# Feed-forward inner loop: the first product of the next block is issued ahead of the second product of this block

## The chip, the cores and the metric

The kernel runs on one core of one Trainium2 chip. The metric is the time of one execution on the device in microseconds (us), median over runs. The engines of the core are named as in the profile: PE (matrix unit) with PEld (its weight loads), DVE (vector), ACT (scalar), POOL (GpSimd) and SP (it only issues transfers here).

## The reference

The input is 2048 tokens of width 256 (8 sequences of 256). They are normalised once, and three things are summed: the input, a state-space mixer of the normalised tokens, and a feed-forward stack of the normalised tokens. The change is in the feed-forward stack:

```
for i in range(6):
    h = gelu(x @ W1[i].T + B1[i])          # 256 -> 1024, exact gelu
    x = h @ W2[i].T + B2[i] + x            # 1024 -> 256
    if i < 5:
        x = layernorm(x) * LN_G[i] + LN_B[i]
out = input + mixer(xn) + x
```

All matrices are float32. The kernel gets its precision from three products of split operands: high part by high part, high by low, and low by high.

## The kernel before

The program has three stages, one after the other: `prepare` (layer norm, projections, about the first 77 us), `mlp` (the feed-forward stack, about 77 to 647 us) and `mix` (the mixer, the rest). Each stage is a block of its own, in which every engine runs its own list of instructions in order, and semaphores join them. `mlp` also carries some work for the later mixer in the gaps of ACT, DVE, POOL and SP: it splits the mixer's weights (L1508 to L1518 on ACT, L1367 on POOL) and prepares its decay tiles (L1636 on DVE, L1524 on ACT, `times_g` L1373 on POOL).

In `mlp` the tokens are 4 blocks of 512 (`NB`), the 1024 hidden rows are 8 tiles of 128 (`KH`), and there are 6 layers (`NL`). All engines walk the same 192 slots: slot m belongs to layer l, block b and hidden tile j. I write layer.block, so 2.1 is block 1 of layer 2. What the engines do in a slot:

- PE: `second_product(l, b, j)` adds hidden tile j of this block to the block's output, 12 matmuls of 256 columns into two banks of PSUM (`rows2`). `first_product` of the same j for the next block (or for block 0 of the next layer) makes a new hidden tile, 6 matmuls of 512 columns, into one of four banks (`p1`, `HB = 4`). In slots j = 2 and j = 5 PE also makes the four `transposes` of one half of the block before; for j = 2 they wait for `norm_done` (L1436).
- ACT: `hidden_tile` runs gelu in place on the hidden tile (L1479), then rounds it to the high part `hhi` (L1483). The second step waits for `second_done` of the tile's old contents, eight tiles earlier (L1482).
- DVE: `h_lo` makes the low part (L1568), two slots behind ACT. It is also what frees the bank of `p1`: `first_product` waits for the low part of the tile four earlier (`hlo_done`, L1428).
- At j = 0 DVE takes the finished output of the block before: `sums` (L1580) waits for its eighth second product, `variances` follows (L1587, L1591, L1593), and then `x_lo` and `h_lo`. POOL turns the variance into an inverse deviation (`inverse_deviation`, L1352). At j = 1 DVE applies it in `normalised`, four instructions (L1598), which wait for POOL's `rstd_done`. Then come two `h_lo`. PE's transposes of slot j = 2 wait for `normalised`; `x_full` (L1607) on DVE and `x_hi` (L1490) on ACT make from them the input of the next layer.
- POOL, behind L1352 in its own order: a low part of mixer weights (L1367), `times_g` (L1373), in block 2 a low part of the next layer's W1 (L1342), another low part of mixer weights (L1367), and then `residual` (L1361, L1363), which waits for `normalised`. Which of these a block has is set by hand, in `WEIGHT_SLOTS` and `UNIT_SLOTS`.
- The second product of tile 0 of a block waits until `sums` has read the output banks (L1450): two of the four sums for the first bank, all four for the other.

The last layer makes no layer norm (`last_sums` L1624 adds straight into the result), and its last block has only second products. Ahead of slot 0, PE makes the eight first products of block 0 of layer 0.

Of the kernel before, what the change touches and what calls it, by code (L numbers as in the profile page):

```python
# [508 lines left out]
def project(pe, dst, w_hi, w_lo, xhi, xlo, b):  # L509

    cols = slice(b * BLK, (b + 1) * BLK)
    passes = [(w, x, k) for k in range(KD) for w, x in ((w_hi, xhi), (w_hi, xlo), (w_lo, xhi))]
    for i, (w, x, k) in enumerate(passes):
        last = pe.matmul(dst, w[:, k, :], x[:, k, cols], start=(i == 0), stop=(i == len(passes) - 1))  # L514
    return last
# [19 lines left out]
def wait_past(eng, sem, count):  # L535

    if not (isinstance(count, int) and count <= 0):
        eng.wait_ge(sem, count)
# [572 lines left out]
def mlp(nc, hidden, dram, w1, w2, b2, ln_g, ln_b, ln_cols, w_xz, w_out, ident, xhi, xlo,  # L1111
        gmat, tokpar, first, tiled):

    with ExitStack() as ctx:
# [82 lines left out]
        def slots(step):  # L1197

            for m in range(NL * NB * KH):
                n, j = m // KH, m % KH  # L1200
                step(m, n // NB, n % NB, j)
# [23 lines left out]
        def before(l, b):  # L1225

            if b == 0:
                return (l - 1, NB - 1) if l else None
            return (l, b - 1) if l < NL - 1 else None
# [190 lines left out]
        @block.tensor  # L1420
        def _(pe):
            def first_product(l, b, j):
                n = NB * l + b
                if b == 0 and l:
                    pe.wait_ge(w1_split, KH * l + j + 1)
                if j == 0 and l:
                    pe.wait_ge(xlo_done, KD * (n - NB + 1))
                wait_past(pe, hlo_done, KH * n + j - HB + 1)  # L1428
                hj = slice(j * P, (j + 1) * P)
                project(pe, p1[j % HB][:], w1hi[:, :, hj], w1lo[:, :, hj], xhi, xlo,  # L1430
                        b).then_inc(first_done, 1)

            def transposes(l, b, k):
                n = NB * l + b
                if k == 0:
                    pe.wait_ge(norm_done, TPB * (n + 1))  # L1436
                wait_past(pe, xlo_done, KD * n + k)
                for t in range(TPB):
                    last = pe.transpose(p3[:, t * P:(t + 1) * P],
                                        u[:, b % 2, t, k * P:(k + 1) * P], ident[:])  # L1440
                last.then_inc(tr_done, 1)

            def second_product(l, b, j):
                n = NB * l + b
                if b == 0:
                    pe.wait_ge(w2_split, KH * l + j + 1)
                pe.wait_ge(hlo_done, KH * n + j + 1)
                for t in range(TPB):
                    if j == 0 and t % 2 == 0:
                        wait_past(pe, u_done, TPB * (n - 1) + t + 2)  # L1450
                    dst = rows2[t]
                    k = slice(t * P, (t + 1) * P)
                    pe.matmul(dst, hhi[:, j, k], w2hi[:, j, :], start=(j == 0 and t % 2 == 0), stop=False)  # L1453
                    pe.matmul(dst, hhi[:, j, k], w2lo[:, j, :], start=False, stop=False)  # L1454
                    last = pe.matmul(dst, hlo[:, j, k], w2hi[:, j, :], start=False,  # L1455
                                     stop=(j == KH - 1 and t % 2 == 1))
                last.then_inc(second_done, 1)

            for j in range(KH):
                first_product(0, 0, j)  # L1460

            def step(m, l, b, j):
                second_product(l, b, j)
                if b < NB - 1:
                    first_product(l, b + 1, j)
                elif l < NL - 1:
                    first_product(l + 1, 0, j)
                if j in (2, 5) and before(l, b):
                    transposes(*before(l, b), (j - 2) // 3)

            slots(step)

        @block.scalar
# [253 lines left out]
```

## Time and profile before

| | |
|---|---|
| Median of 3 runs | 1471.48 us (1471.33 to 1472.62) |
| Profiled execution | 1472.52 us |
| Its span, first to last instruction | 1470.7 us |
| Mean granted clock of PE over the span | 0.986 |
| PE busy | 1406.1 us (96% of the span) |
| PEld busy | 1194.4 us (81%) |
| DVE busy | 1171.6 us (80%) |
| ACT busy | 1180.1 us (80%) |
| POOL busy | 1076.0 us (73%) |
| Chain that ended last | PE 52% of the span, DVE 2%, ACT 1% |

Busy time is the union of an engine's instructions, and idle time of an engine that isn't the bottleneck costs nothing. In the rows, a line number is that of the kernel file, and "x4" means four like instructions merged into one row, whose time is from the start of the first to the end of the last. Behind a row may stand, in square brackets, how long the engine was idle before it and what released it. The ends of matmuls are modelled, so distances between starts are the better measure on PE.

### The profile page before, as it was taken

The numbers are of one execution on the slowest core, as the hardware profiler recorded it, in microseconds if no ns is written. First come the engines' busy times: TensorE is split into PE (matmuls) and PEld (weight loads), VectorE is DVE, ScalarE is ACT, GpSimd is POOL, SyncE is SP. The second block draws the span as 40 slices with busy tenths as digits, with TensorE's granted clock in tenths as the row PEclk, the third lists the DMA queues.
The fourth block names the chain that finished last, engine by engine and source line by source line (L and its number), as shares of the span: only waits on it lengthen the run. The fifth ranks groups of instructions, "written<-read, shape, count | busy, mean of one in ns | idle before, by whom it ended". The sixth has DMA issues, their size and how long they took to land.

```text
span 1470.7 us, 27134 instructions
## 1 busy us (share of the span) xinstructions
PE 1406.1 (96%) x9432; PEld 1194.4 (81%) x9432; DVE 1171.6 (80%) x2366; ACT 1180.1 (80%) x1973; POOL 1076.0 (73%) x754
## 2 busy tenths in 40 slices
PE   6689999999999999967999999999999999999996
PEld 5579989899888898965888888788888888888885
DVE  6937787787787877328898898989898989898985
ACT  5669888798887888528888888888888888888882
POOL 2547767768686777216788888879787978798886
PEclk9799999999999999989999999999999999999999
DMA  5059575373764754444343443434443534254534
GB/s 168 15 180 291 182 237 190 130 242 135 207 206 140 240 162 148 162 165 146 101 130 120 115 137 125 142 104 148 118 148 97 155 109 158 94 159 108 154 82 139
DMA packets 120088, 220.17 MB, mean 150 GB/s; under 512 B 20176, under 2 KB 40912, under 8 KB 118352
## 3 DMA queue, kind: packets, MB, share of 16 engines
q1 hardware_dynamic: 119952, 218.44, 47.3%
q8 instruction: 75, 1.23, 0.3%
q14 instruction: 61, 0.50, 0.1%
HBM read 157.57 MB, written 60.82 MB: 148 GB/s over the span
## 4 chain that ended last, share of the span: by engine, by line
PE 52%; DVE 2%; ACT 1%; DMA 0%; issue 0%; SPq 0%; DVEq 0%; ACTq 0%
PE mix_pab L514 23%; PE mix_py L801 12%; PE mix_pt L779 5%; PE mix_po L819 4%; PE mix_po L820 4%; PE mix_po L821 4%; DVE mix_xt L530 1%; DMA mix_srow<-cs_rows 0%; DVE mix_acc L1070 0%; DVE xt L530 0%; PE mix_pt L832 0%; DVE mix_acc L1058 0%; DVE mix_py L1029 0%; DVE mix_dec L1014 0%; ACT xt L879 0%
## 5 line engine op out<-in xcount | busy, mean ns | idle before, releaser
L709 POOL TENSOR_TENSOR mix_dec<-mix_dec,gmat 128x768 f32<-128x768 f32 x192 | 353.0, 1854 | 131.0 <-ACT mix_dec L907 71.7
L1014 DVE SCALAR_TENSOR_TENSOR mix_dec<-mix_srow,tokpar,mix_floor 128x128 f32<-128x128 f32 (+1 forms) x768 | 236.4, 373 | 7.6 <-DMA mix_srow<-cs_rows 7.6
L1453 PE MATMUL mlp_p<-mlp_w2hi,mlp_hhi 128*128 128x256 f32 x768 | 219.3, 286 | 1.2 <-DVE mlp_u L1580 1.2
L514 PE MATMUL mix_pab<-xhi,mix_whi 128*128 128x512 f32 x496 | 204.6, 412 | 15.1 <-DMA mix_wlo<-w_split 11.6
L1455 PE MATMUL mlp_p<-mlp_w2hi,mlp_hlo 128*128 128x256 f32 x768 | 217.0, 283 | 0.0
L1454 PE MATMUL mlp_p<-mlp_w2lo,mlp_hhi 128*128 128x256 f32 x768 | 216.5, 282 | 0.0
L1479 ACT ACTIVATE mlp_p<-mlp_p,mlp_b1c 128x512 f32<-128x512 f32 x192 | 127.5, 664 | 94.9 <-PE mlp_p L514 94.5
L514 PE MATMUL mix_pab<-xhi,mix_wlo 128*128 128x512 f32 x496 | 196.8, 397 | 0.0
L514 PE MATMUL mix_pab<-xlo,mix_whi 128*128 128x512 f32 x496 | 196.6, 396 | 0.0
L1568 DVE TENSOR_TENSOR mlp_hlo<-mlp_p,mlp_hhi 128x512 fp32r<-128x512 f32 x192 | 128.6, 682 | 80.7 <-ACT mlp_hhi L1483 80.7
L801 PE MATMUL mix_py<-mix_dec,mix_xtok 128*64 128x256 f32 (+1 forms) x2048 | 188.6, 331 | 3.3 <-ACT mix_xtok L938 2.7
L801 PEld LDWEIGHTS mix_py<-mix_dec,mix_xtok 128*64 128x64 f32 x2048 | 127.8, 137 | 62.5 <-issue 17.0
L699 POOL TENSOR_TENSOR mix_glo<-mix_yg,mix_ghi 128x512 fp32r<-128x512 f32 x128 | 164.3, 1295 | 5.2 <-ACT mix_ghi L948 5.2
L717 POOL TENSOR_TENSOR mix_sqacc<-mix_sqacc,mix_sq 128x512 f32<-128x512 f32 x124 | 159.3, 1297 | 2.6 <-ACT mix_sq L929 2.6
L1373 POOL TENSOR_TENSOR mlp_unit<-mlp_unit,gmat 128x768 f32<-128x768 f32 x64 | 118.3, 1856 | 54.2 <-ACT mlp_unit L1524 54.2
L514 PE MATMUL mlp_p<-xhi,w1hi 128*128 128x512 f32 x384 | 152.2, 396 | 4.8 <-DVE mlp_hlo L1568 3.9
L514 PE MATMUL mlp_p<-xhi,w1lo 128*128 128x512 f32 x384 | 152.6, 397 | 0.0
L1453 PEld LDWEIGHTS mlp_p<-mlp_w2hi,mlp_hhi 128*128 128x128 f32 x768 | 144.6, 188 | 9.7 <-POOL mlp_w2lo L1347 3.2
L514 PE MATMUL mlp_p<-xlo,w1hi 128*128 128x512 f32 x384 | 152.0, 396 | 0.0
L530 DVE SCALAR_TENSOR_TENSOR xt<-mix_pab,mix_conv,xt 128x1020 f32<-128x1020 f32 (+2 forms) x90 | 114.7, 1274 | 45.2 <-ACT xt L879 40.4
L530 DVE SCALAR_TENSOR_TENSOR mix_xt<-mix_pab,mix_conv,mix_xt 128x1020 f32<-128x1020 f32 (+2 forms) x96 | 122.3, 1274 | 35.0 <-ACT mix_xt L879 29.9
L1454 PEld LDWEIGHTS mlp_p<-mlp_w2lo,mlp_hhi 128*128 128x128 f32 x768 | 144.8, 188 | 6.3
(147 smaller groups left out, 3765.8 us busy)
## 6 DMA issues: line engine op xcount, KB each, us to landing
mix_srow<-cs_rows SPq DMA_DIRECT2D x192, 256.0 KB, 4.8
dec_units<-mlp_unit SPq DMA_DIRECT2D x64, 384.0 KB, 4.0
mix_dec<-dec_units SPq DMA_DIRECT2D x32, 768.0 KB, 8.0
mlp_srow<-cs_rows SPq DMA_DIRECT2D x64, 256.0 KB, 6.2
mlp_wraw<-w_xz SPq DMA_DIRECT2D x31, 256.0 KB, 3.2
w_split<-mlp_bhi SPq DMA_DIRECT2D x31, 256.0 KB, 2.1
w_split<-mlp_wraw SPq DMA_DIRECT2D x31, 256.0 KB, 2.5
mix_whi<-w_split SPq DMA_DIRECT2D x31, 256.0 KB, 4.7
```

The costliest lines, as they stand in the source:

```text
L514: last = pe.matmul(dst, w[:, k, :], x[:, k, cols], start=(i == 0), stop=(i == len(passes) - 1))
L530: return dve.scalar_tensor_tensor(d[:, :, k:SEQ], s[:, :, 0:SEQ - k], weight, d[:, :, k:SEQ], ALU.mult, ALU.add)
L699: pool.tensor_tensor(glo[:, t.par, cols(b)], yg[:, b, :], ghi[:, t.par, cols(b)].bitcast(F32), ALU.subtract).then_inc(glo_done, 1)
L709: pool.tensor_tensor(d, d, g, ALU.mult).then_inc(g_done, 1)
L717: pool.tensor_tensor(sqacc[:, cols(b)], sqacc[:, cols(b)], sq[:, b % 2, :], ALU.add).then_inc(sq_added, 1)
L801: last = pe.matmul(py[b % 2][hp, i], xtok[:, b % 2, 2 * s + j, hp], ring(c, b)[:, s, h, m], start=(j == 0), stop=(j == 1))
L1014: last = dve.scalar_tensor_tensor(ring(c, b)[:, s, h, k], srow[:, b, h, i], tokpar[:, tile, HPT * c + h:HPT * c + h + 1], floor[:, 0:1].br ...
L1453: pe.matmul(dst, hhi[:, j, k], w2hi[:, j, :], start=(j == 0 and t % 2 == 0), stop=False)
L1454: pe.matmul(dst, hhi[:, j, k], w2lo[:, j, :], start=False, stop=False)
L1455: last = pe.matmul(dst, hlo[:, j, k], w2hi[:, j, :], start=False, stop=(j == KH - 1 and t % 2 == 1))
L1479: act.activation(p1[j % HB][:], p1[j % HB][:], ACT.Gelu, bias=b1c[:, j:j + 1]).then_inc(gelu_done, 1)
L1568: dve.tensor_tensor(hlo[:, j, :], p1[j % HB][:], hhi[:, j, :].bitcast(F32), ALU.subtract).then_inc(hlo_done, 1)
```

## The change

Inside the slot loop of PE the two products change places. The transposes stay at the end of the slot. No instruction is added or taken away, and the lists of the other engines stay as they are.

```diff
             def step(m, l, b, j):
-                second_product(l, b, j)
                 if b < NB - 1:
                     first_product(l, b + 1, j)
                 elif l < NL - 1:
                     first_product(l + 1, 0, j)
+                second_product(l, b, j)
                 if j in (2, 5) and before(l, b):
                     transposes(*before(l, b), (j - 2) // 3)
```

## Rows read from the trace of the kernel before

**Rows 1.** Windows: busy us per engine (count), PE clock, DMA share, GB/s.
```profile
90.00:650.00 560.00, 554.31 (x3585) 499.45 (x3583) 401.94 (x882) 442.59 (x683) 376.34 (x270) 1.00 0.58 187
```

**Rows 2.** Timeline of PE, slots 1 and 2 of block 2.1: start us, us, engine, line.
```profile
310.00 0.40 PE L514 MATMUL mlp_p<-xhi,w1hi 128*128 128x512 f32 x1
...
311.40 0.28 PE L1453 MATMUL mlp_p<-mlp_w2hi,mlp_hhi 128*128 128x256 f32 x1
...
312.82 0.40 PE L514 MATMUL mlp_p<-xhi,w1hi 128*128 128x512 f32 x1
...
314.22 0.60 PE L1439 MATMUL mlp_p<-ident,mlp_u 128*128 128x128 f32 x4
314.58 0.37 PE L1453 MATMUL mlp_p<-mlp_w2hi,mlp_hhi 128*128 128x256 f32 x1
314.78 0.28 PE L1454 MATMUL mlp_p<-mlp_w2lo,mlp_hhi 128*128 128x256 f32 x1
```

**Rows 3.** Timeline of DVE at the start of block 2.1.
```profile
304.65 1.42 DVE L1580 TENSOR_TENSOR mlp_u<-mlp_p,mlp_res 128x256 f32<-128x256 f32 x4 [1.37 <-PE mlp_p L1455]
...
309.68 4.42 DVE L1598 TENSOR_SCALAR mlp_u<-mlp_u,mlp_mv,mlp_rstd 128x256 f32<-128x256 f32 x4
314.03 1.27 DVE L1568 TENSOR_TENSOR mlp_hlo<-mlp_p,mlp_hhi 128x512 fp32r<-128x512 f32 x2
```

**Rows 4.** Timeline of POOL at the start of block 2.1.
```profile
308.19 1.02 POOL L1352 TENSOR_TENSOR mlp_rstd<-mlp_vare,mlp_mhalf 128x4 f32<-128x4 f32 x1 [0.82 <-DVE mlp_vare L1593]
309.18 1.29 POOL L1367 TENSOR_TENSOR mlp_wraw<-mlp_wraw,mlp_bhi 128x512 fp32r<-128x512 f32 x1
310.43 1.89 POOL L1373 TENSOR_TENSOR mlp_unit<-mlp_unit,gmat 128x768 f32<-128x768 f32 x1
312.29 1.34 POOL L1367 TENSOR_TENSOR mlp_oraw<-mlp_oraw,mlp_bhi 128x512 fp32r<-128x512 f32 x1
```

**Rows 5.** Timeline of PE and DVE in block 2.2.
```profile
337.67 0.60 PE L1439 MATMUL mlp_p<-ident,mlp_u 128*128 128x128 f32 x4
...
333.16 3.44 DVE L1598 TENSOR_SCALAR mlp_u<-mlp_u,mlp_mv,mlp_rstd 128x256 f32<-128x256 f32 x4
```

**Rows 6.** Timeline of POOL in block 2.2.
```profile
331.65 1.02 POOL L1352 TENSOR_TENSOR mlp_rstd<-mlp_vare,mlp_mhalf 128x4 f32<-128x4 f32 x1 [0.90 <-DVE mlp_vare L1593]
...
333.89 1.90 POOL L1373 TENSOR_TENSOR mlp_unit<-mlp_unit,gmat 128x768 f32<-128x768 f32 x1
336.64 0.74 POOL L1342 TENSOR_TENSOR w1lo<-w1raw,w1hi 128x256 fp32r<-128x256 f32 x1 [0.85 <-ACT w1hi L1495]
337.34 1.29 POOL L1367 TENSOR_TENSOR mlp_oraw<-mlp_oraw,mlp_bhi 128x512 fp32r<-128x512 f32 x1
```

**Rows 7.** Timeline of DVE and POOL at the start of block 2.3.
```profile
354.86 1.52 DVE L1593 TENSOR_SCALAR mlp_vare<-mlp_mv 128x4 f32<-128x4 f32 x1
...
354.50 1.86 POOL L1373 TENSOR_TENSOR mlp_unit<-mlp_unit,gmat 128x768 f32<-128x768 f32 x1
```

**Rows 8.** Timeline before block 3.0 (PE, DVE), then before block 2.0 (PE).
```profile
374.75 0.40 PE L514 MATMUL mlp_p<-xhi,w1hi 128*128 128x512 f32 x1
...
375.65 1.41 DVE L1580 TENSOR_TENSOR mlp_u<-mlp_p,mlp_res 128x256 f32<-128x256 f32 x4
...
281.57 0.40 PE L514 MATMUL mlp_p<-xhi,w1lo 128*128 128x512 f32 x1
282.21 0.36 PE L1453 MATMUL mlp_p<-mlp_w2hi,mlp_hhi 128*128 128x256 f32 x1 [0.24 <-DVE mlp_u L1580]
```

**Rows 9.** Timeline of PE and DVE where the last block begins.
```profile
632.55 0.40 PE L514 MATMUL mlp_p<-xhi,w1hi 128*128 128x512 f32 x1
...
632.82 1.42 DVE L1624 TENSOR_TENSOR mlp_res<-mlp_p,mlp_res 128x256 f32<-128x256 f32 x4 [2.31 <-PE mlp_p L1455]
```

**Rows 10.** Timeline of PE in the mixer, and a window around it.
```profile
676.46 0.50 PE L514 MATMUL mix_pab<-xhi,mix_whi 128*128 128x512 f32 x1 [1.67 <-DVE mix_xt L530]
...
663.00:680.00 17.00, 12.61 (x87) 9.33 (x88) 15.25 (x28) 12.27 (x22) 10.90 (x7) 1.00 0.54 158
```

## The prediction, made before the change was run

> **What bounds the kernel now.** I read the page first, for the busy shares, then the windows over the feed-forward stage. There PE is busy for 554.31 of 560 us at full clock, and every other engine has gaps [rows 1]. So in this stage PE's own instructions set the time, and a change in their order can matter only in two ways: by a wait that PE gets or loses, or by what it costs to go from one kind of matmul to another. Then I read the timeline of PE for the length of a slot: six matmuls of the first product take 311.40 - 310.00 = 1.40 us, twelve of the second 312.82 - 311.40 = 1.42 us, together 2.82, and a group of transposes adds 314.58 - 314.22 = 0.36 [rows 2]. Last I read DVE and POOL where a block's output is finished, since the layer norm of that output has to be back before the transposes of slot 2.
>
> **The change, part by part.** Nothing is added: 1152 matmuls of the first product, 2304 of the second and 160 transposes stay, and no other engine's list and no transfer moves. What moves is, within each slot, the end of the second product: from 1.42 into the slot to 2.82, that is 1.40 later. The end of the first product comes 1.42 earlier.
>
> *Who gains nothing.* Gelu may start earlier, but the high part waits for the second product of its slot, which now ends with the slot. Before, ACT had gelu and the rounding both to do after the slot's end, and now the rounding alone. ACT is never later than before, and as PE doesn't wait for it in this stage, this is worth 0.
>
> *Who is later: `sums`.* In block 2.1 `sums` begins at 304.65, having waited 1.37 for the second product [rows 3]; it will begin 1.40 later. Everything up to the variance follows directly, POOL's L1352 waits for the variance (idle for 0.82 before it, so it has no slack either) and ends at 309.21 + 1.40 = 310.61 [rows 4]. Behind it POOL runs three instructions without a gap, 309.18 to 313.63, and they move along to 310.58 to 315.03. The four `normalised` last 4.42 us, from 309.68 to 314.10 [rows 3]. That is far more than four free ones: the first three each end just behind an instruction of POOL, and only the fourth runs alone, 314.10 - 313.63 = 0.47 behind POOL's last. In block 2.2 two run alone, and the end is 336.60 - 335.79 = 0.81 behind POOL's L1373 [rows 5, 6]. By the difference a free one takes 0.34, and a caught one ends 0.13 behind POOL's instruction. The end of `normalised` is thus set by POOL, and it moves with POOL: 315.03 + 0.47 = 315.50.
>
> *Block x.1.* The transposes start at 314.22 [rows 2], 0.12 after `normalised`. PE is there at 312.82 + 1.40 = 314.22 in any case, in the new order too, as the slot holds the same matmuls. So all slack is used up today. New start: 315.50 + 0.12 = 315.62, a wait of 1.40. The next thing on PE is now a first product, which needs the low part made right behind `normalised`: its end is today 314.03 + about 0.68 = 314.71 [rows 3], then 316.11, with 0.05 for the semaphore 316.16, where PE is ready at 315.62 + 0.36 = 315.98. That is 0.18 more. Before, a second product stood here, which didn't need it. Together **1.58**.
>
> *Block x.2.* Today the slack is 337.67 - 336.60 = 1.07, less 0.12 for the semaphore [rows 5]. L1352 ends at 331.65 + 1.02 + 1.40 = 334.07, L1373 at 335.79 + 1.40 = 337.19 [rows 6]. Today POOL is then idle for 0.85, as L1342 waits for ACT, and two `normalised` slip through. ACT is not later than before, so at 337.15 L1342 is ready at once, and runs to 337.89, with L1367 behind it to 339.14. So the third `normalised` is caught by L1342 and the fourth by L1367: end 339.14 + 0.13 = 339.27, transposes at 339.39, a wait of 1.72; with 0.18 for the low part, **1.90**. If the two were not caught, the end would be 337.19 + 0.81 = 338.00, the transposes at 338.12, and the sum 0.45 + 0.18 = **0.63**. I take 1.90, since in block 2.1 POOL's back-to-back instructions caught three of three.
>
> The Trainium skill (page "SBUF — State Buffer", section "Who interferes with whom") says of a vector instruction in a two-port mode, such as a `tensor_scalar`, and a GpSimd instruction that "whoever issues first gets the shared pair for the whole instruction; the other fully blocks". By that rule the two would be caught, 1.90; a softer sharing of the port would leave block x.2 nearer to 0.63. The trace agrees with the rule in the three that end behind POOL's [rows 3, 4].
>
> *Block x.3.* The small L1593 lasts 1.52 us, since it is held until POOL's `times_g` ends at 354.50 + 1.86 = 356.36 [rows 7]. It will be issued at 354.86 + 1.40 = 356.26, still before that end. The lateness is swallowed: **0**.
>
> *Block x.0 (of layers 1 to 5).* Here `sums` is late for a reason of DVE's own. In rows 9 a sum starts 0.27 after the matmul that follows the second product; by that, the sum before block 3.0 could start at 374.75 + 0.27 = 375.02, and starts at 375.65 [rows 8]. PE pays for this: it begins the second product of block 2.0 at 282.21 and not at 281.57 + 0.23 = 281.80, 0.41 late. With the second product 1.40 later, `sums` moves by only 1.40 - 0.63 = 0.77, while its reader moves by 1.40, so the wait goes: **-0.41**.
>
> *The last block.* It has no first products, so in the new order its first second product follows the last one of the block before with nothing between. The sums of L1624 start 0.27 after that moment [rows 9], two of them end (0.33 apart, 0.42 each) 0.75 later: with the semaphore **1.1**, once. Before, a first product of 1.40 covered this.
>
> *Order of the matmuls.* Each slot still has one step from first to second and one back. Only the 40 groups of transposes get other neighbours. Today the matmul behind them takes 0.20 to the next start where 0.12 is usual [rows 2]; the new neighbour has 512 columns. No row shows that pair. I take 0, and 0.08 either way, 40 times, is 3.2 us as a bound on each side.
>
> *Sum.* The pattern comes once per layer boundary, five times: 5 x (1.58 + 1.90 + 0 - 0.41) + 1.1 = 16.5 us. No cover is left behind it: the stages are joined end to end, so the later end of this stage moves the mixer as a whole. The profiled execution, 1472.52, would become 1489.0; the median, 1.04 lower, **1488.0 us**.
>
> **Rivals.**
>
> *Only partly caught* (0.13). The two `normalised` of block x.2 slip through: 5 x (1.58 + 0.63 - 0.41) + 1.1 = 10.1, so 1481.6. For it: ACT's earlier gelu could shift POOL's list. Against it: POOL has its inputs early.
>
> *Not late at all* (0.09). The wait that I charge to `sums` is hidden, as in block x.3, by POOL's own work in all blocks: 5 x (-0.41) + 1.1 = -1.0, so 1470.5. Against it stands the idle time of POOL before L1352 in 2.1 and 2.2, ended by the variance [rows 4, 6].
>
> *Faster* (0.06). As before, no transposes are late, and the wide first product hides the 0.08 behind each group of transposes: -1.0 - 3.2 = -4.2, so 1467.3. It decides from where the transposes of block x.1 start no later than now: past 0.6 us there (five times, 3 us) it is gone.
>
> *More waits, or a slower clock* (0.12). The ring of four banks could make the first product wait in the other blocks' slots too: 0.7 us in ten more slots is 7 us, so 1495. Or the stalls could cost clock: one slot at half speed behind each of ten stalls is 28 us, so 1516. Against the second: in the mixer PE stood still for 1.67 us, and the clock granted around it stayed at 1.00 [rows 10]; my longest stall is 1.72.
>
> **How the numbers follow.** The forecast has 0.60, with its own range of 1484 to 1492 (the 3.2 and some tenths of the stalls). The partly caught case reaches down to 1478. The range is 1478 to 1495 us: it leaves out the two cases at or below today's time (0.15) and the upper tail of the last rival. Within 0.2% is 3 us. Faster by more: 0.06. Within: 0.09. Slower: 0.85.
>
> **What would show it.** In the new profile the transposes (L1439) should show ten waits for L1598, five near 1.4 and five near 1.7, where today's are all about nothing; `normalised` in block x.2 should last about 5.2 us (334.1 to 339.3) against 3.44; ten short waits of the first product for L1568 at 0.2; no wait of L1453 for L1580 in blocks x.0, and one of 1.1 at the last block; the mixer's length should be the same. I would be wrong if POOL's instructions behind L1352 don't move with it, or if in the new slots ACT falls back and the ring of banks empties.

## The result, and the profile after

The changed kernel takes 1488.99 us (median of 4, 1487.62 to 1491.37) against 1471.65 us for the kernel before on the same chip; the ratio is 1.0118, with a 95% interval of 1.0101 to 1.0136. That is slower by 17.3 us; 16.5 were forecast. The profiled execution of the changed kernel took 1491.37 us, with a span of 1489.6, which is 18.9 more than before.

Where those 18.9 us lie can be read from the starts of matmuls. This table runs from the first matmul of a part to that of the next; the slots run from the first matmul of slot 0 to that of slot 191:

| Part | before, us | after, us | difference |
|---|---|---|---|
| `prepare` to the first matmul of `mlp` | 77.5 | 76.7 | -0.8 |
| eight first products ahead of slot 0 | 16.97 | 16.52 | -0.4 |
| slots 0 to 191 | 549.44 | 565.88 | **+16.44** |
| slot 191 to the first matmul of `mix` | 13.19 | 13.23 | 0.0 |
| `mix` to the end of the span | 813.63 | 817.21 | +3.6 |

The slots carry the effect. The mixer's 3.6 us are looked at below. First the waits of PE in the new trace: engine and line, what it waited for, us in total, times, longest.

```profile
PE mlp_p L1439 <- DVE mlp_u L1598: 13.6, 10, 1.6
...
PE mlp_p L1453 <- DVE mlp_res L1624: 1.0, 1, 1.0
```

Ten waits of the transposes for `normalised`, one of the second product for `last_sums`, and none of L1453 for L1580: the waits that the forecast had named. Over the stage, PE is now idle for 19 of 575 us, at a granted clock of 1.00, the upper level of 2.4 GHz (compare [rows 1]):

```profile
90.00:665.00 575.00, 556.04 (x3582) 501.63 (x3580) 396.05 (x881) 439.86 (x680) 375.54 (x269) 1.00 0.56 181
```

Block 2.1 on PE, after (compare [rows 2]):

```profile
316.20 0.40 PE L514 MATMUL mlp_p<-xhi,w1hi 128*128 128x512 f32 x1
...
320.34 0.66 PE L1439 MATMUL mlp_p<-ident,mlp_u 128*128 128x128 f32 x4 [1.17 <-DVE mlp_u L1598]
320.94 0.50 PE L514 MATMUL mlp_p<-xhi,w1hi 128*128 128x512 f32 x1
```

Slot 2 begins at 316.20 and its products end their turn 2.82 later, at 319.02. The transposes start at 320.34, 1.32 late. From them to the next product it is 0.60 instead of 0.36, another 0.24. The same stretch on DVE (compare [rows 3]) and on POOL (compare [rows 4]):

```profile
310.84 1.42 DVE L1580 TENSOR_TENSOR mlp_u<-mlp_p,mlp_res 128x256 f32<-128x256 f32 x4 [3.39 <-PE mlp_p L1455]
...
315.44 4.85 DVE L1598 TENSOR_SCALAR mlp_u<-mlp_u,mlp_mv,mlp_rstd 128x256 f32<-128x256 f32 x4
320.21 1.28 DVE L1568 TENSOR_TENSOR mlp_hlo<-mlp_p,mlp_hhi 128x512 fp32r<-128x512 f32 x2
...
314.38 1.02 POOL L1352 TENSOR_TENSOR mlp_rstd<-mlp_vare,mlp_mhalf 128x4 f32<-128x4 f32 x1 [2.86 <-DVE mlp_vare L1593]
315.38 1.29 POOL L1367 TENSOR_TENSOR mlp_wraw<-mlp_wraw,mlp_bhi 128x512 fp32r<-128x512 f32 x1
316.62 1.90 POOL L1373 TENSOR_TENSOR mlp_unit<-mlp_unit,gmat 128x768 f32<-128x768 f32 x1
318.48 1.34 POOL L1367 TENSOR_TENSOR mlp_oraw<-mlp_oraw,mlp_bhi 128x512 fp32r<-128x512 f32 x1
```

The wait of `sums` for the second product has grown from 1.37 to 3.39, and POOL waits 2.86 instead of 0.82 for the variance. POOL's three instructions follow at once and end at 319.82; `normalised` ends at 320.29, again 0.47 behind. The first product waits for the low part that ends at 320.21 + 0.68 = 320.89, and starts 0.05 later.

Block 2.2, after: DVE, PE and POOL (compare [rows 5, 6]):

```profile
340.48 5.25 DVE L1598 TENSOR_SCALAR mlp_u<-mlp_u,mlp_mv,mlp_rstd 128x256 f32<-128x256 f32 x4
...
345.79 0.66 PE L1439 MATMUL mlp_p<-ident,mlp_u 128*128 128x128 f32 x4 [1.58 <-DVE mlp_u L1598]
346.39 0.50 PE L514 MATMUL mlp_p<-xhi,w1hi 128*128 128x512 f32 x1
...
340.42 1.29 POOL L1367 TENSOR_TENSOR mlp_wraw<-mlp_wraw,mlp_bhi 128x512 fp32r<-128x512 f32 x1
341.66 1.91 POOL L1373 TENSOR_TENSOR mlp_unit<-mlp_unit,gmat 128x768 f32<-128x768 f32 x1
343.54 0.78 POOL L1342 TENSOR_TENSOR w1lo<-w1raw,w1hi 128x256 fp32r<-128x256 f32 x1
344.28 1.31 POOL L1367 TENSOR_TENSOR mlp_oraw<-mlp_oraw,mlp_bhi 128x512 fp32r<-128x512 f32 x1
```

POOL's idle 0.85 us ahead of L1342 is gone, and with it the gap in which the third and the fourth `normalised` had slipped through. The four now last 5.25 us against 3.44, and each of them ends about 0.15 behind one of POOL's four (L1367, L1373, L1342, L1367); the last ends at 345.73, POOL's last at 345.59.

Block 2.3, after (compare [rows 7]):

```profile
361.35 1.42 DVE L1580 TENSOR_TENSOR mlp_u<-mlp_p,mlp_res 128x256 f32<-128x256 f32 x4 [1.95 <-PE mlp_p L1455]
...
364.64 0.17 DVE L1593 TENSOR_SCALAR mlp_vare<-mlp_mv 128x4 f32<-128x4 f32 x1
...
362.26 1.86 POOL L1373 TENSOR_TENSOR mlp_unit<-mlp_unit,gmat 128x768 f32<-128x768 f32 x1
```

L1593 isn't held any more: `times_g` ends at 364.12, ahead of it, and the four sums, the statistics and L1593 take 3.46 us (361.35 to 364.81) where they took 4.80 (351.58 to 356.38). That is 1.34 of the 1.40 given back, and the transposes stay on time. They would have been nearly on time without it: before the change they had 1.40 us of slack in this block, from the end of `normalised` (357.52 + 2.21 = 359.73) to their own start, which PE sets.

```profile
357.52 2.21 DVE L1598 TENSOR_SCALAR mlp_u<-mlp_u,mlp_mv,mlp_rstd 128x256 f32<-128x256 f32 x4
...
361.13 0.60 PE L1439 MATMUL mlp_p<-ident,mlp_u 128*128 128x128 f32 x4
```

The start of the last block, after (compare [rows 9]): PE stands still until two of the sums are there.

```profile
646.26 0.39 PE L514 MATMUL mlp_p<-xhi,w1lo 128*128 128x512 f32 x1
649.08 0.36 PE L1453 MATMUL mlp_p<-mlp_w2hi,mlp_hhi 128*128 128x256 f32 x1 [1.01 <-DVE mlp_res L1624]
...
648.18 1.42 DVE L1624 TENSOR_TENSOR mlp_res<-mlp_p,mlp_res 128x256 f32<-128x256 f32 x4 [4.34 <-PE mlp_p L1455]
```

### The profile page after: what moved, and what is told of

Read it like the earlier page. It is cut to its first block, busy times and chain, and to the rows that moved or that the text cites. A ratio compares the mean times of both kernels' runs of the same rounds, so it can differ in the third digit from the quotient of the medians.

```text
span 1489.6 us, 27134 instructions
## 1 busy us (share of the span) xinstructions
PE 1411.5 (95%) x9432; PEld 1200.6 (81%) x9432; DVE 1166.3 (78%) x2366; ACT 1178.4 (79%) x1973; POOL 1075.4 (72%) x754
## 4 chain that ended last, share of the span: by engine, by line
PE 51%; DVE 1%; ACT 1%; issue 1%; DMA 1%; POOL 0%; SPq 0%; DVEq 0%; ACTq 0%; POOLq 0%
PE mix_pab L514 23%; PE mix_py L801 11%; PE mix_pt L779 4%; PE mix_po L819 4%; PE mix_po L820 4%; PE mix_po L821 4%; DMA mix_srow<-cs_rows 1%; DVE mix_xt L530 1%; DVE mix_acc L1070 0%; DVE xt L530 0%; POOL mix_dec L709 0%; PE mix_pt L832 0%; DVE mix_dec L1014 0%; ACT xt L879 0%; SPq L521 0%
## 5 line engine op out<-in xcount | busy, mean ns | idle before, releaser
L514 PE MATMUL mix_pab<-xhi,mix_whi 128*128 128x512 f32 x496 | 206.0, 415 | 15.9 <-DMA mix_wlo<-w_split 11.7
L1453 PE MATMUL mlp_p<-mlp_w2hi,mlp_hhi 128*128 128x256 f32 x768 | 215.8, 281 | 1.0 <-DVE mlp_res L1624 1.0
L1568 DVE TENSOR_TENSOR mlp_hlo<-mlp_p,mlp_hhi 128x512 fp32r<-128x512 f32 x192 | 128.5, 682 | 65.4 <-ACT mlp_hhi L1483 65.4
L1483 ACT CAST mlp_hhi<-mlp_p 128x512 fp32r<-128x512 f32 x192 | 112.7, 587 | 63.5 <-PE mlp_p L1455 59.8
L514 PE MATMUL mlp_p<-xhi,w1hi 128*128 128x512 f32 x384 | 156.3, 407 | 4.4 <-DVE mlp_hlo L1568 3.4
L1373 POOL TENSOR_TENSOR mlp_unit<-mlp_unit,gmat 128x768 f32<-128x768 f32 x64 | 118.2, 1855 | 48.2 <-ACT mlp_unit L1524 48.2
L1453 PEld LDWEIGHTS mlp_p<-mlp_w2hi,mlp_hhi 128*128 128x128 f32 x768 | 144.6, 188 | 9.7 <-issue 1.2
```

Of the source, the lines that this page charges most:

```text
L1568: dve.tensor_tensor(hlo[:, j, :], p1[j % HB][:], hhi[:, j, :].bitcast(F32), ALU.subtract).then_inc(hlo_done, 1)
```

## The experiments

Each of the eight kernels is compared with the kernel before on the same chip; "slots" is again the time from the first matmul of slot 0 to that of slot 191 in its profile, where the kernel before has 549.44.

| Kernel | median, us | ratio, 95% interval | slots, against before |
|---|---|---|---|
| changed kernel | 1488.99 | 1.0118 (1.0101 to 1.0136) | +16.44 |
| slot 7 alone | 1501.31 | 1.0204 (1.0187 to 1.0221) | +30.16 |
| slots 0 to 6 | 1470.21 | 0.9992 (0.9983 to 1.0001) | -1.27 |
| slot 0 alone | 1470.74 | 0.9994 (0.9985 to 1.0004) | -2.41 |
| new order, lighter POOL | 1481.69 | 1.0073 (1.0058 to 1.0088) | +10.10 |
| slots 7 and 0 | 1486.71 | 1.0090 (1.0070 to 1.0111) | +14.76 |
| the same, block 0 to 1 alone | 1480.25 | 1.0045 (1.0029 to 1.0060) | +6.79 |
| the same, block 1 to 2 alone | 1482.41 | 1.0059 (1.0041 to 1.0078) | +8.82 |
| the same, block 2 to 3 alone | 1474.23 | 1.0007 (0.9997 to 1.0017) | +1.13 |

The first four of the eight are compared with runs of the kernel before whose median is 1471.52 us, the last four with runs of 1472.63, the changed kernel with 1471.65. So the last column, from one trace of each kernel, leaves the mixer out, and the median holds it.

All but the lighter POOL differ from the kernel before in one condition alone (here that of the first kernel). It adds four lines, so DVE's L1568, L1580, L1598 and L1624 are L1572, L1584, L1602 and L1628 in their traces.

```diff
             def step(m, l, b, j):
-                second_product(l, b, j)
+                late = j == KH - 1
+                if not late:
+                    second_product(l, b, j)
                 if b < NB - 1:
                     first_product(l, b + 1, j)
                 elif l < NL - 1:
                     first_product(l + 1, 0, j)
+                if late:
+                    second_product(l, b, j)
```

**Slot 7 alone** (`late = j == KH - 1`).

> The products change places in slot 7 of each block alone; the other seven slots keep the order of before. My theory (what costs is that the eighth second product, which the sums wait for, ends 1.40 us later, so that the layer norm comes late to the transposes): nearly the whole loss is here, 5 x (1.40 + 1.72 - 0.41) + 1.1 = 14.7 us over before, or up to 16.5 where the 0.18 of the low part also shows; ten waits of L1439 for L1598. Rival (the loss is spread over all slots, by the ring of four banks or by the change of matmul kinds): an eighth of it, about 2 us.

Measured: +29.8 us, twice what I expected, and more than the whole change. My kernel did something else besides: with slot 7 in the new order and slot 0 in the old one, nothing stands between the eighth second product of a block and the first of the next. So the wait that the changed kernel has once, ahead of the last block, came at all 23 borders. Engine and line, what it waited for, us in total, times, longest:

```profile
PE mlp_p L1453 <- DVE mlp_u L1584: 20.7, 20, 1.0
...
PE mlp_p L1453 <- DVE mlp_res L1628: 3.0, 3, 1.0
...
PE mlp_p L1439 <- DVE mlp_u L1602: 1.5, 5, 0.3
```

By the starts, each border costs 1.27 us, which is 0.8 more than before at the five layer starts; and as PE stands still there, the layer norm is hardly late at the transposes any more (0.10 in x.1, 0.53 in x.2). The rival's 2 us is refuted, but the kernel doesn't separate what it was meant to separate. The kernels with slots 7 and 0 mend that.

**Slots 0 to 6** (`late = j < KH - 1`).

> The products change places in slots 0 to 6, and slot 7 keeps the order of before. My theory: the loss is gone. The five waits of the second product at a layer's start go too (5 x 0.49 as the two traces show them, -2.4 us), and five waits of at most 0.18 for the low part may come (+0.9): -2.4 to -1.5 us against before. Rival (spread over all slots): seven eighths of the loss, +14 us.

Measured: -1.3 us in the median, and -1.27 in the slots. Seven eighths of the new order cost nothing; the rival expected 14. In the slots -2.4 comes from the five layer starts, and 0.2 are lost five times in block x.1, slot 2, where the first product waits for the low part. The time itself can't tell -1.3 from no change.

**Slot 0 alone** (`late = j == 0`).

> The products change places in slot 0 alone. My theory: the first product of slot 0 now stands between the eighth second product of a block and the first one of the next, twice as much cover for the sums, so the wait of L1453 for L1580 at five layer starts goes: -2.4 us against before, and nothing else. Rival (the five waits are of no weight, as PE had slack behind them): 0.

Measured: -2.41 in the slots, as expected, and no wait of L1453 for L1580 in the trace. The median moved by -0.8, and the interval reaches from -2.2 to +0.6 us, so whether this version beats the kernel before isn't shown by its time.

**The new order with a lighter POOL.** The list of POOL changes, on top of the changed kernel, so that this low part comes behind `residual`:

```diff
-                for k in weights(m, 2):
+                for k in weights(m, 3):
                     if k % 2:
                         split_low(splits(k), oraw[:, :, 0:DM], o_low,
```

> The new order as in the changed kernel, and POOL's low part of the output weights (the second L1367) moves behind the residual. My theory (the end of the layer norm is set by POOL's back-to-back instructions, which hold DVE's normalised one by one): in block x.1 two of four are caught and not three, wait 0.39 + 0.18; in block x.2 three and not four, wait 0.81 + 0.18; with -0.41 and +1.1 that is 5 x (0.57 + 0.99 - 0.41) + 1.1 = +6.9 us over before, 1478.5, which is 10 us below the changed kernel. Rival (the lateness of the sums of 1.40 alone sets the waits, whatever POOL does): as the changed kernel, 1488 to 1489.

Measured: +10.2 us over before, 7.3 below the changed kernel. The rival falls. The two prices came out: in block x.1 the slot of the transposes cost 0.60 more than before (0.57 expected), in block x.2 1.02 more (0.99). Block 2.1 shows how; `normalised` here, then POOL:

```profile
313.00 3.87 DVE L1598 TENSOR_SCALAR mlp_u<-mlp_u,mlp_mv,mlp_rstd 128x256 f32<-128x256 f32 x4
...
312.94 1.29 POOL L1367 TENSOR_TENSOR mlp_wraw<-mlp_wraw,mlp_bhi 128x512 fp32r<-128x512 f32 x1
314.18 1.89 POOL L1373 TENSOR_TENSOR mlp_unit<-mlp_unit,gmat 128x768 f32<-128x768 f32 x1
316.95 2.41 POOL L1361 TENSOR_TENSOR mlp_res<-mlp_u,mlp_grow 128x1024 f32<-128x1024 f32 x1 [0.88 <-DVE mlp_u L1598]
```

With one instruction of POOL fewer the end moves up from 4.85 to 3.87 us, and it lies 316.87 - 316.07 = 0.80 behind POOL's L1373, which is the distance of two free ones. The 3.3 us that I missed (3.2 by the starts) lie in block x.0: the moved instruction now comes ahead of two `times_g` there, so that these hold L1593 longer (1.32 us, against 0.17 in the changed kernel), the low part behind it is late, and the first product of slot 1 waits for it.

```profile
287.62 1.32 DVE L1593 TENSOR_SCALAR mlp_vare<-mlp_mv 128x4 f32<-128x4 f32 x1
288.86 0.68 DVE L1614 TENSOR_TENSOR xlo<-mlp_p,xhi 128x512 fp32r<-128x512 f32 x1
289.46 0.68 DVE L1568 TENSOR_TENSOR mlp_hlo<-mlp_p,mlp_hhi 128x512 fp32r<-128x512 f32 x1
...
290.19 0.50 PE L514 MATMUL mlp_p<-xhi,w1hi 128*128 128x512 f32 x1 [0.36 <-DVE mlp_hlo L1568]
```

**Slots 7 and 0** (`late = j in (0, KH - 1)`).

> The products change places in slots 7 and 0 of each block, so that a first product still stands between the eighth second product and the next block's first one (which the kernel with slot 7 alone had lost), and slot 3 keeps the order of before. My theory: the two late layer norms at full price, without the 0.18 for the low part: 5 x (1.40 + 1.72 - 0.49) + 1.2 = +14.4 us over before, with ten waits of L1439 for L1598. Rival (the order in slots 1 to 6 has a share of the loss): below +8.

Measured: +14.1 us, and +14.76 in the slots, with the same ten waits as the changed kernel:

```profile
PE mlp_p L1439 <- DVE mlp_u L1602: 13.6, 10, 1.6
```

So the order in slots 1 to 6 has no share in the loss but the wait for the low part in slot 3 (16.44 - 14.76 = 1.7 us for ten of them).

**One border between blocks at a time** (`late = (b, j) in ((0, KH - 1), (1, 0))`, then `((1, KH - 1), (2, 0))`, then `((2, KH - 1), (3, 0))`).

> The same in one place per layer: slot 7 of block 0 and slot 0 of block 1. My theory: only block x.1's transposes are late, 5 x 1.40 = +7.0 us over before. Rival (a late layer norm costs the same in each block, a quarter of the whole each): +4.

> The same at slot 7 of block 1 and slot 0 of block 2. My theory: POOL's L1342 and its second L1367 catch the third and the fourth normalised, 5 x 1.72 = +8.6 us over before; if the two slipped through, 5 x 0.45 = +2.3. Rival (each block the same): +4.

> The same at slot 7 of block 2 and slot 0 of block 3. My theory: the lateness of the sums is swallowed, as the small L1593 was held by POOL until later anyway or the slack of 1.4 us takes it, so 0 in the five layers with a norm, and +1.2 once in the last layer, where no first product stands behind: +1.2 us over before. Rival (each block the same): +4.

Measured: +7.6, +9.8 and +1.6 us in the medians, and +6.79, +8.82 and +1.13 in the slots, each within 0.3 us of what was expected there. The waits in their traces, of the kernel for block 0 to 1:

```profile
PE mlp_p L1439 <- DVE mlp_u L1602: 5.7, 5, 1.2
```

of the kernel for block 1 to 2:

```profile
PE mlp_p L1439 <- DVE mlp_u L1602: 7.8, 5, 1.6
```

and of the kernel for block 2 to 3:

```profile
PE mlp_p L1453 <- DVE mlp_res L1628: 1.0, 1, 1.0
```

The two prices are different, and the third is 0 but for the last layer. A price that were the same at each border is refuted. The sum of the three, with the gain of the slot 0 kernel, is 6.79 + 8.82 + 1.13 - 2.41 = 14.33, against 14.76 for the kernel that has all four.

## Why the prediction was right

*PE sets the time of the stage, and the new order costs only by waits.* Right. The ten groups of transposes of j = 2 in blocks x.0 and x.3, and all twenty of j = 5, take the same 0.36 and 0.09 in their slots as before; the 3.2 us that I had kept on either side for the new neighbours of the transposes weren't needed.

*`sums` 1.40 later.* Right: the wait of L1580 grew by 2.02 in block 2.1, of which 1.40 is the later second product; the rest is that DVE had its other work done sooner.

*Block x.1, 1.58 forecast.* By the starts 7.76 / 5 = 1.55, and 0.03 in the slot behind. Its parts were off by a little in opposite ways: the transposes 1.32 late (1.40 forecast) and the low part 0.24 (0.18). The cause is one and the same: I had carried over the distance of 0.12 between `normalised` and the transposes, but part of that was PE's own turn; when PE truly waits it starts 0.06 behind in all ten (here 320.29 to 320.34).

*Block x.2, 1.90 forecast.* By the starts 9.87 / 5 = 1.97, and 0.03 in the slot behind; in block 2.2 the transposes come 1.74 late (1.72 forecast), and the low part adds 0.24 (0.18). The instructions were caught as said, and the lighter POOL shows that it is POOL's list that sets the end: one instruction of POOL fewer took 7.3 us off the changed kernel. This also bears out the Trainium skill (page "SBUF — State Buffer", section "Who interferes with whom"): the one that comes second waits for the whole of the other's instruction. The partly caught rival's 0.63 isn't seen in any of the five layers.

*Block x.3, 0 forecast.* Right in size. In its manner the step missed: I had L1593 still held until POOL's `times_g` ended. In the trace POOL was done 0.5 us ahead of it, since ACT, which gets its gelu sooner in the new order, had served POOL 0.6 us sooner against the slot's start. The lateness was given back by a shorter L1593 (0.17 for 1.52) and not by its waiting for the same end. I had also left out the 1.40 us of slack of these transposes, which would have taken nearly all of the lateness by itself.

*Block x.0, -0.41 forecast.* The wait went. The gain is (2.07 + 0.37) / 5 = 0.49: I had left out the 0.08 that the slot behind the wait had cost as well. *The last block, 1.1 forecast:* 1.17, and 0.07 in the next slot.

*The sum.* 16.45 were worked out for the stage, 16.44 measured. So close a match is partly luck: block x.2 cost 0.10 more than forecast in each layer and the last block 0.14 more, while block x.0 gave back 0.08 more in each layer.

*The mixer, taken as fixed.* This step missed. In the profiled executions the mixer took 813.6 us before and 817.2 after, and among the experiments, which don't touch it, from 812.9 to 817.2. In the changed kernel the difference lies in its first 26 us. Before, and after, 50 us from where the mixer's matmuls begin, and then the 6 us that begin about 13 us behind that point:

```profile
657.00:707.00 50.00, 41.73 (x248) 30.96 (x250) 43.62 (x92) 40.40 (x71) 31.38 (x20) 0.95 0.47 152
...
670.00:676.00 6.00, 4.79 (x43) 3.25 (x41) 5.55 (x8) 5.18 (x7) 4.42 (x4) 1.00 0.56 102
```

```profile
672.00:722.00 50.00, 40.79 (x231) 30.07 (x232) 40.00 (x82) 36.91 (x65) 29.97 (x19) 0.88 0.50 154
...
685.00:691.00 6.00, 6.00 (x16) 4.20 (x18) 2.75 (x6) 1.80 (x3) 2.44 (x2) 0.50 0.66 129
```

The granted clock averages 0.88 instead of 0.95 there. PE stands still ahead of the mixer for 11.6 us before and 11.7 after, and the mixer's first microseconds run at 0.50 (the lower level, 1.2 GHz). After the change the clock falls to 0.50 once more. The ten traces fall into two kinds. In the five with a mixer of 812.9 to 813.6 us (before, slot 7 alone, slot 0 alone, block 0 to 1, block 2 to 3) the clock, once it is back at 1.00, stays there until near the end. In the five with 815.8 to 817.2 us it falls again 12 to 14 us behind the mixer's first matmul. (In the kernel for block 1 to 2 that explains 2.4 of the 3.5 us; the rest lies in the last 30 us.) Where it falls, PE has just waited for `mix_xt`, or still waits: 1.74 to 3.34 us in these five, 1.22 to 1.66 in the others. What decides between the two kinds was not tried. It need not be the order of the products: slot 0 alone is of the one kind and slots 0 to 6 of the other.

The median lies 1 us above the forecast. The mixer would explain it, but only one of the four executions has a trace: 1487.62 and 1487.68 us, with a mean granted clock of 0.986 and 0.987, lie within 0.4 us of the forecast, and 1490.30 and 1491.37 us, the profiled one, had 0.983 and 0.984.

The stalls in the stage itself cost no clock: it stayed at 1.00 with ten idle stretches of up to 1.6 us, so in the stage the half-speed rival had nothing.

## What to carry to other kernels

When an engine that sets the time gets its work in another order, the work itself is free to move, and the price is in the last piece of each group that others wait for: here an eighth of the change carries nearly all of the loss. Follow that last piece to where its result comes back, and compare slack by slack at each border, since the same 1.40 us cost 1.4, 1.8 and twice nothing at four borders with different neighbours. And when two borders are cut apart in an experiment, look at what now stands next to each other: the kernel with slot 7 alone made a new wait larger than the one it was to measure.

## What the runs showed of the hardware that was not expected

A `tensor_scalar` of DVE on 128x256 that takes 0.40 us by itself ended about 0.15 us behind the POOL instruction that it met, and in the stretches read here POOL's back-to-back instructions got ahead of it each time: four DVE instructions lasted 1.80, 3.87, 4.85 or 5.25 us with one, two, three or four of POOL's in the way. And the same mixer took from 812.9 to 817.2 us by whether the granted clock fell to 0.50 a second time, 12 to 14 us behind its first matmul. That is more than the gain of the best version here (2.4 us in the slots), and can hide it in the medians.
